# Spilled edges in halves of 61 in place of 64, gathered 125 rows at a time

## The edit

A half keeps 64 lanes of a column but takes 61 edges, so the second half of a column ends at lane 124, and each gather of spilled rows, in the layers and in the convolution, names 125 rows. The halves and places are found by dividing by 61 in place of shifting by 6, in ten more chained steps of each turn of the list; the last 32 lanes of the buffer are cleared once; two runs of empty instructions ahead of the convolution's loop have a new length.

```diff
-    HALF = LANES // 2
+    HALF, HALF_EDGES = LANES // 2, 61
+    GATHERED = HALF + HALF_EDGES
-    MAX_HALVES = E // HALF + BLOCKS
+    MAX_HALVES = E // HALF_EDGES + BLOCKS
...
-                        g.indirect_dma_start(out=spill_rows[:, t, :], out_offset=None, in_=table,
+                        g.indirect_dma_start(out=spill_rows[0:GATHERED, t, :], out_offset=None, in_=table,
                                              in_offset=bass.IndirectOffsetOnAxis(
-                                                 ap=spill_rec[:, t, 0:1].bitcast(I32), axis=0)
+                                                 ap=spill_rec[0:GATHERED, t, 0:1].bitcast(I32), axis=0)
                                              ).then_inc(spill_gathered[k // 3], 16)
...
-                    g.indirect_dma_start(out=spill_rows[:, t, :], out_offset=None, in_=feature_table,
+                    g.indirect_dma_start(out=spill_rows[0:GATHERED, t, :], out_offset=None, in_=feature_table,
...
+            def whole_halves(chain, halves, rest, off, as_int, edges):
+                chain(v.tensor_scalar(as_int, edges, 1.0 / HALF_EDGES, None, ALU.mult))
+                chain(v.tensor_copy(halves, as_int))
+                chain(v.scalar_tensor_tensor(rest, halves, -float(HALF_EDGES), edges, ALU.mult, ALU.add))
...
-            LIST_STEPS = 2 * 3 + 8
+            LIST_STEPS = 2 * 3 + 18
...
+            dve.wait_ge(list_free, turns + 1)
+            step(v.memset(spill_rows[96:LANES, :, :], 0.0))
...
-            for _ in range(108):
+            for _ in range(79):
                 v.engine_nop()
```

More of the change, by code:

```diff
@@ L220, in build_gnn @@
         half_number = sb("half_number", [LANES, HALF_COLS])[:, :]
-        SPACE = 42800
+        SPACE = 42760
         space = sb("space", [LANES, SPACE])
@@ L281, in build_gnn @@
         list_row = carve(LIST_COLS).bitcast(I32)
-        place_f = carve(2, LIST_COLS)
+        place_f = carve(3, LIST_COLS)
+        halves_off = carve(BLOCKS)
         total_i = carve(BLOCKS).bitcast(I32)
@@ L969, in _ @@
             dve.wait_ge(list_summed, turns + 1)
[L970 to L973, removed]
+            def whole_halves(chain, halves, rest, off, as_int, edges):
+                chain(v.tensor_scalar(as_int, edges, 1.0 / HALF_EDGES, None, ALU.mult))
+                chain(v.tensor_copy(halves, as_int))
+                chain(v.scalar_tensor_tensor(rest, halves, -float(HALF_EDGES), edges, ALU.mult, ALU.add))
+                chain(v.tensor_scalar(off, rest, 0.0, None, ALU.is_lt))
+                chain(v.tensor_tensor(halves, halves, off, ALU.subtract))
+                chain(v.scalar_tensor_tensor(rest, off, float(HALF_EDGES), rest, ALU.mult, ALU.add))
+                chain(v.tensor_scalar(off, rest, float(HALF_EDGES), None, ALU.is_ge))
+                chain(v.tensor_tensor(halves, halves, off, ALU.add))
+                chain(v.scalar_tensor_tensor(rest, off, -float(HALF_EDGES), rest, ALU.mult, ALU.add))
+            step(v.tensor_reduce(list_run, list_totals.rearrange("p (t b) -> p b t", t=QUAD), AX, ALU.add))
+            step(v.tensor_scalar(list_run, list_run, float(HALF_EDGES - 1), None, ALU.add))
+            whole_halves(step, block_halves, halves_upto, halves_off, total_i, list_run)
             step(v.tensor_tensor_scan(halves_upto, block_halves, block_halves, 0.0, ALU.add, ALU.max))
             step(v.tensor_tensor(list_run, halves_upto, block_halves, ALU.subtract))
-            step(v.tensor_scalar(list_run, list_run, float(HALF), None, ALU.mult))
+            step(v.tensor_scalar(list_run, list_run, float(HALF_EDGES), None, ALU.mult))
             step(v.tensor_tensor(half_passed,
@@ L1010, in _ @@
                 v.tensor_scalar(list_empty, list_rec[:, 1, :, BLOCK_AT], 0.0, None, ALU.is_lt)
-                list_step(v.tensor_copy(place_i[:, 0, :], list_place))
-                v.tensor_scalar(place_i[:, 1, :], place_i[:, 0, :], LANES.bit_length() - 1, None, ALU.arith_shift_right)
-                list_step(v.tensor_scalar(place_i[:, 2, :], place_i[:, 0, :], LANES - 1, None, ALU.bitwise_and))
+                whole_halves(list_step, place_f[:, 0, :], place_f[:, 1, :], place_f[:, 2, :], place_i[:, 0, :], list_place)
+                list_step(v.tensor_copy(place_i[:, 0, :], place_f[:, 0, :]))
+                v.tensor_scalar(place_i[:, 1, :], place_i[:, 0, :], 1, None, ALU.arith_shift_right)
+                list_step(v.tensor_scalar(place_i[:, 2, :], place_i[:, 0, :], 1, None, ALU.bitwise_and))
                 v.tensor_copy(place_f[:, 0, :], place_i[:, 1, :])
-                list_step(v.tensor_copy(place_f[:, 1, :], place_i[:, 2, :]))
+                list_step(v.tensor_copy(place_f[:, 2, :], place_i[:, 2, :]))
+                list_step(v.scalar_tensor_tensor(place_f[:, 1, :], place_f[:, 2, :], float(HALF), place_f[:, 1, :],
+                                                 ALU.mult, ALU.add))
                 list_step(v.scalar_tensor_tensor(place_f[:, 0, :], place_f[:, 1, :], float(SPILL_COLS), place_f[:, 0, :],
```

## The computation

```python
def _max_cut_grad(x, src, dst, edge_weight, num_nodes):
    msg = x[src] * edge_weight[:, None]
    return jax.ops.segment_sum(msg, dst, num_segments=num_nodes)

def lift_step(h, wb):          # 8 layers; 4 more end in tanh, without the norms
    W, b = wb
    g = _l2_normalize(_max_cut_grad(h, src, dst, edge_weight, N))
    out = jnp.concatenate([h, g], axis=1) @ W + b
    return (_l2_normalize(out), None)

h = relu(layernorm(x)); x = x + L0(h)      # the 12 layers
h = relu(layernorm(x)); x = x + L1(h)      # the convolution
```

## Baseline

| what | us |
|---|---|
| time, median of three (13316.8 to 13327.81) | 13326.35 |
| the profiled execution: its time / its span | 13277.71 / 13276.1 |
| sorting, list and marks, 0 to 3390 | 3390 |
| the 12 layers with their dense steps, 3390 to 9200 | 5810 |
| convolution of the slots, 9392 to 12960 | 3568 |
| convolution of the spilled edges, 12960 to the end | 316 |
| from one chained small VectorE step of the list loop to the next | 0.20 |
| VectorE memset of 128 x 2048 f32 | 1.77 |

### Profiler output for the unedited kernel

The page is one execution under the profiler, slowest core; times in us unless marked ns, Lnnn a source line. Parts: engine busy times, 40 slices in busy tenths (PEclk is TensorE's granted clock), DMA queues, the critical chain, the costliest instruction groups (busy, mean ns, idle before and its releaser), DMA issues.

```text
span 13276.1 us, 342907 instructions
## 1 busy us (share of the span) xinstructions
PE 8760.3 (66%) x127954; PEld 5926.6 (45%) x127967; DVE 9667.6 (73%) x22902; ACT 3228.9 (24%) x7830; POOL 5001.6 (38%) x5027
## 2 busy tenths in 40 slices
PE   2444444400567667667667677677799999999995
PEld 1333333300456556556556566566444444444442
DVE  7666666637666566666666666666899999999996
ACT  0000000028211111111111121121343333333332
POOL 3666666610111111111101111111566666666662
PEclk9999999985778778778778788788555555555555
DMA  3000000038546345346445355455111111111111
GB/s 148 21 21 21 21 21 21 20 125 287 169 130 171 114 132 168 115 132 168 121 129 164 117 144 167 129 144 163 32 31 31 31 33 31 31 31 33 32 31 18
DMA packets 589888, 1210.19 MB, mean 91 GB/s; under 512 B 174306, under 2 KB 204223, under 8 KB 578983
## 3 DMA queue, kind: packets, MB, share of 16 engines
q1 hardware_dynamic: 433688, 1057.84, 25.0%
q0 software_dynamic: 146832, 68.64, 5.9%
q10 hardware_dynamic: 8348, 67.94, 2.2%
HBM read 1051.25 MB, written 140.48 MB: 90 GB/s over the span
## 4 chain that ended last, share of the span: by engine, by line
PE 31%; DVE 21%; issue 17%; another core or an unknown queue 7%; DMA 3%; ACT 1%; DVEq 1%; POOL 1%; SPq 0%; POOLq 0%; ACTq 0%
PE psum L1728 10%; PE psum L1760 8%; PE psum L1743 6%; DVE space L1303 4%; PE psum L1845 3%; DVE space L1335 2%; DMA space<-src_rows 2%; DVE space L1272 2%; DVE space L1344 2%; DVE space L1339 2%; PE psum L1805 1%; PE psum L1832 1%; DVE space L1350 1%; DVE space L1299 1%
## 5 line engine op out<-in xcount | busy, mean ns | idle before, releaser
L1845 PE MATMUL psum<-w_mix,space 65*128 65x448 f32 x4144 | 3283.5, 974 | 375.5 <-DVE space L1303 255.2
L669 POOL TENSOR_TENSOR claim_out<-claim_in 128x1 f32<-128x1 f32 x443 | 95.2, 215 | 6823.1 <-DMA table<-space 2747.3
L741 POOL DMA_INDIRECT space<-feature_table,space x2000 | 2416.2, 1208 | 617.6 <-issue 617.3
L1091 DVE TENSOR_TENSOR space<-psum,space 128x320 f32<-128x320 f32 x2400 | 1066.5, 486 | 1762.0 <-PE psum L1743 1737.5
L1845 PEld LDWEIGHTS psum<-w_mix,space 65*128 65x128 f32 x4144 | 1306.5, 330 | 1710.2 <-issue 1416.6
L1486 ACT ACTIVATE space<-psum 128x375 f32<-128x375 f32 x2400 | 950.6, 435 | 3950.2 <-PE psum L1728 2854.5
L1760 PE MATMUL psum<-space 128*128 128x96 bf16 x24000 | 1447.0, 213 | 417.2 <-issue 363.5
L1728 PE MATMUL psum<-space 128*32 128x125 fp8e4 x72000 | 1481.4, 230 | 323.1 <-issue 317.7
L678 POOL DMA_INDIRECT slots<-space x1568 | 1511.5, 964 | 449.3 <-issue 417.9
L1760 PEld LDWEIGHTS psum<-space 128*128 128x128 fp8e4 x24000 | 1186.7, 100 | 653.5 <-issue 543.0
L1728 PEld LDWEIGHTS psum<-space 128*32 128x32 bf16 x72000 | 1161.9, 100 | 629.5 <-issue 624.0
(11 more groups left out here) (274 smaller groups left out, 11873.9 us busy)
## 6 DMA issues: line engine op xcount, KB each, us to landing
space<-marks SPq DMA_DIRECT2D x2400, 320.0 KB
space<-src_rows SPq DMA_DIRECT2D x102, 640.0 KB, 4.7
marks<-space SPq DMA_DIRECT2D x100, 640.0 KB, 3.2
space<-distances ACTq DMA_DIRECT2D x100, 640.0 KB
space<-block_ids SPq DMA_DIRECT2D x198, 200.0 KB
slots<-space SPq DMA_DIRECT2D x82, 448.0 KB, 9.7
space<-feature_table,space POOLq DMA_INDIRECT x2072
slots<-space POOLq DMA_INDIRECT x1608, 2.1
```

Source lines behind the costliest of these rows:

```text
L741: g.indirect_dma_start(out=gathered_rows[0:SLOTS, half, t, :], out_offset=None, in_=feature_table, in_offset=bass.IndirectOffsetOnAxis(ap= ...
L1091: v.tensor_tensor(row[:, half, :], slots_of_unit[:, half, :], slot_w[:, bass.ds(at * UNIT_TILES + k * HALF_TILES, HALF_TILES)].rearrange(" ...
L1845: last = mm(radial[:, t, 0:MIX_S + MIX_V], hidden[:, slot, t * LANES:(t + 1) * LANES], w2_mix[:, :], start=True, stop=True)
```

## Expected

It took gather batches stopping TensorE in the layers as the cost: 1,199 us, less a tenth, about 1,080 off 13,326; convolution savings of 15 to 20 us stood against some 16 us added. Forecast 12,250 us, between 12,080 and 12,650.

## Timing with the edit

The kernel now needs 1.4% less time.

The changed kernel takes 13,137.99 us (13,117.82 to 13,154.56) against 13,326.14 for the kernel before, beside it on the same chip: a ratio of 0.9861, with a 95% interval of 0.9848 to 0.9875. That is 1.4% faster, 188 us, where 1,076 had been forecast.

The account below looks back on a forecast made before the run.

Parts of the forecast that it names:

- 1,076 had been forecast: Whole kernel: the time was to fall from 13,326 us to a predicted 12,250 us.
- the batches of gathers hold up the layers: Layers: each batch of eight gathers stops the other engines and costs 11.1 us, though nobody waits for its rows.
- the prediction's sum: Layers: 11.1 us times 9 batches times 12 layers, 1,199 us, to be saved before a tenth was taken off.
- 125 rows would leave the supply of code alone: Layers: 128-row gathers were read as blocking code loads for TensorE; 125-row gathers were expected not to.
- the 1,080 us: Layers: saving of about 1,080 us, the 1,199 less a tenth for gathers still sharing DMA engines with the marks.
- The stalls in the convolution's spilled part: Spilled part of the convolution: stalls of 5 to 7 us in each third should go, saving about 15 to 20 us.
- some 16 us of added work before the layers: Added cost: ten list steps in five turns (10 us), the memset, first divisions and longer fill, some 16 us together.
- The rival named, that the standstill lasts as long as GpSimd works: Layers: any gathers stop the engines, each batch costs 2 us more, time 13,560 us; chance of slower 0.10.

## Review

### Why the prediction was wrong in size

The direction was right and the size was not. The main cause of the measured 188 us: GpSimd's gathers stop TensorE's stream of instructions whatever rows they name, and dearly so when the next gather follows at once. A 125-row gather takes GpSimd 1.20 us in place of 0.95, so the gathers of a batch start 1.51 us apart in place of 1.25, and between them a few more matmuls get through. The part of a layer in which rows are picked (from ScalarE's first copy of picked rows to its last) fell from 396.0 to 381.4 us, 14.6 us in each of 12 layers, 176 us. With 128 rows in the layers put back alone, the kernel took what it had taken before (ratio 0.9997, 0.9987 to 1.0006), so the gain is shown to lie in the 125 rows. That they gain by the spacing is inferred from the runs below: no run has 128-row gathers 1.51 us apart.

- **That the batches of gathers hold up the layers, for 11.1 us each, though nobody waits for their rows: right.** With the gathers of the layers left out, the kernel took 12,120.73 us against 13,235.04 with 128 rows, a difference of 1,114 us, with one execution of the first; the prediction's sum had 1,199.
- **That 125 rows would leave the supply of code alone: this step failed**, and with it the 1,080 us. It rested on VectorE, which was busy 45.2 of 46 us under the slots' 125-row gathers and 20.3 of 31 under the 128-row ones behind them. For VectorE that carried over: in the convolution's spilled part it was busy 30.4 of 31 us after the change. But one VectorE instruction there lasts 0.45 us by the median, and a matmul of the layers starts every 0.02 us in a good stretch (44 in 0.82 us). TensorE eats instructions far faster, and for it a batch still cost some 9.3 us in place of 11.1. Evidence from a slow consumer of instructions was carried to a fast one; TensorE's own row under the slots' gathers could not have warned, for it ran only 125 matmuls in those 46 us. That the difference between the engines is their rate of instructions is argued from these numbers, and no run varies it.
- **What stands in its place:** the rate at which the gathers follow one another sets their price. With eight 128-row gathers spread over eight units, and nothing else changed about them, the kernel took 12,605.69 us, 0.951 of before; with 125 rows so spread 12,643.53 us. With 127 rows, which keep GpSimd 2.55 us each and so space themselves, it took 12,559.34 us. With 16 rows, 1.14 us apart, it took 13,264.7 us in one execution, 26 us more than the kernel before beside it. So some 650 us of the 1,080 forecast were there to be had, by the spacing and not by the count of 125. Part of this comes by way of TensorE's granted clock, which averaged 0.86 before, 0.87 after the change and 0.98 with the gathers spread; no run parts the clock's share from that of the stops.
- **The rest of the sum.** The stalls in the convolution's spilled part: 15 to 20 us expected, 26.8 us gone. Against it, some 16 us of added work before the layers; it took 29.0 us. A turn of the list grew from 23.0 to 25.1 us, 10 us over five turns, as forecast, and the memset with its step took 2.5 us; the sort's last staged row came 7.7 us later and the making of the marks took 5.9 us longer, which the sum did not have.
- **The rival named, that the standstill lasts as long as GpSimd works:** also wrong. It gave 13,560 us; GpSimd's batch did grow by 2 us, and the cost of a batch fell by some 1.8.

The rows' layout, the number of DMA engines that a gather's rows are laid on, was the tempting story behind the result, and for gathers that are spread out the runs rule it out as the price. The Trainium skill's page "DMA: Bandwidth & Descriptors", in "Why a DMA increments its semaphore by 16 and not by 1", says that a transfer goes to the largest number of engines up to 16 that divides the slowest dimension of both its sides, here its partitions. The packets recorded agree for two of the three counts: 16 packets of 1,024 bytes for a gather of 128 rows and 5 of 3,200 bytes for one of 125; a gather of 127 has three packets of 4,096 bytes and one of 3,968, and the trace doesn't say on which engines. Yet spread over units, gathers in 16 packets cost 0.57 us each and those in 5 packets 0.60, by what the picking part of a layer takes beyond that of the run without gathers.

What stays open is where in the chip a gather holds up the instructions. The first stop of a batch is not made by the moving of its rows: in 100 of the 108 batches of the kernel before, TensorE's first stop began (by the median 0.84 us after the first gather) before the first packet of the batch's rows, none of which came sooner than 1.67 us. Nor do the stops look like waits for a block of code on its way: in a batch of the kernel before whose gathers ran from 3936.55 to 3946.49 us, one packet of 16,384 bytes of the instruction queue began at 3937.19 and took 1.42 us, the next began at 3951.53, and between the two TensorE went on in short runs of one to five matmuls with stops between them. After the change such packets took 1.07 us by the median when they began inside a batch, the others 0.97. The Trainium skill's page "Runtime: NRT & Kernel Launch", in "Instruction fetch mechanics", tells of blocks of 16 KiB, fetched ahead, with the cost of passing from one to the next mostly hidden; the size agrees with these packets, and the stops seen here come on top of it. The stops begin about a microsecond after GpSimd's first gather and end within about two of the batch's last. That they are held instructions is read from "issue", idle time in which the profile knows of no wait; no run shows the place itself.

### What to carry to other kernels

A gather that nobody waits for can still cost the engine with the densest instruction stream over a microsecond (1.27 us here), if many are issued back to back: look for lumps of a few instructions with "issue" before each, and set the trace of that engine beside GpSimd's. Spread such gathers one at a time over the work they run beside, which here took 5% off the time of the kernel before, with all 128 rows of a gather kept in the layers. Look at the granted clock on both sides of a batch too. And when a mechanism is read off one engine, ask whether the engine that matters makes the same demand on it.

### What the runs showed of the hardware that had not been expected

- A gather of 16 rows keeps GpSimd 0.84 us, of 128 rows 0.94, of 125 rows 1.20 and of 127 rows 2.55: one row less can take 2.7 times as long.
- Gathers 1.25 us apart leave TensorE lumps of three to five matmuls in 0.75 us; gathers 3.46 us apart cost it one stop of 0.47 to 0.49 us each in the stretch that was looked at. By the median the stop began 0.83 us after a gather that came alone, and 0.84 us after the first of a batch before the change.
- The cost of one gather of 128 rows fell from 1.27 to 0.57 us when the gathers were spread out.
- The first stop of a batch begins before any row moves, in 100 of 108 batches: 0.84 us after the first gather by the median, with the first packet no sooner than 1.67 us after it, in the kernel before.
- The granted clock fell amid the stops of a batch and stayed down behind them: 0.50 for some 8 us behind the last gather of one batch, where 60 picking matmuls took 1.76 us in place of 1.04.
